# Sine part in one reversed read, output copies of the rear attention on ScalarE

## What was changed

The two half-wide products with the sine table become one over 512 elements, whose input is read with its halves of 32 swapped by a negative step. The sixteen output copies become ScalarE copies, placed behind the weights' copies in ScalarE's order; they leave VectorE's order, where everything else keeps its sequence. The orders of TensorE and GpSimd stay.

```diff
-    "h_cols": [[123], [154], [163], [195]],
-    "square": [[126, 127, 130, 132], [155, 156, 159, 160], [166, 167, 173, 174], [197, 198, 200, 201]],
-    "turned": [[136, 138, 143, 144], [164, 165, 168, 171], [181, 182, 185, 186], [204, 207, 208, 210]],
-    "exp": [[142, 145, 147, 148], [170, 172, 175, 179], [184, 187, 189, 191], [209, 211, 213, 215]],
-    "ptw": [[146, 150, 151, 152], [176, 177, 180, 183], [188, 192, 194, 196], [212, 214, 216, 217]],
+    "h_cols": [[123], [158], [167], [205]],
+    "square": [[126, 127, 130, 132], [159, 160, 163, 164], [170, 171, 177, 178], [209, 210, 212, 213]],
+    "turned": [[136, 138, 143, 144], [168, 169, 172, 175], [187, 188, 193, 194], [216, 219, 220, 222]],
+    "exp": [[142, 145, 147, 148], [174, 176, 179, 184], [192, 195, 197, 199], [221, 223, 225, 228]],
+    "ptw": [[146, 150, 152, 154], [180, 181, 185, 189], [196, 200, 203, 206], [224, 226, 229, 231]],
+    "ot": [[151, 153, 155, 156], [182, 186, 190, 191], [201, 204, 207, 208], [227, 230, 232, 233]],
+    "gelu_table": [[234], [157], [214], [237]],
...
-    "ot": [[180, 181, 183, 185], [228, 232, 236, 239], [252, 254, 256, 257], [286, 289, 290, 291]],
...
@@ -951,6 +951,14 @@
                     act.wait_ge(d["pv"], at(j, "pv", i - 1))
                 A.copy(ptw[:, i % 2], ps[:, bank(j, 2), :].rearrange("p (n q) -> p n q", n=NP)).then_inc(d["ptw"], 1)
 
+            def window_out(j, i):
+
+                act.wait_ge(d["pv"], at(j, "pv", i + 1))
+                if j >= 2 and i == 0:
+                    act.wait_ge(d["wo"], j - 1)
+                A.copy(ot[j % 2][:, :, i * W:(i + 1) * W], ps[:, bank(j, 3), 0:NP * W]
+                       .rearrange("p (n q) -> p n q", n=NP)).then_inc(d["ot"], 1)
+
             def ff_columns(j):
 
                 l = j // 2
@@ -990,6 +998,8 @@
                         window_exp(j, i)
                     for i in placed(s, ACT_AT["ptw"][j]):
                         window_turned(j, i)
+                    for i in placed(s, ACT_AT["ot"][j]):
+                        window_out(j, i)
                     for _ in placed(s, ACT_AT["h_cols"][j]):
                         shifted_columns(j)
                     for i in placed(s, ACT_AT["v_rows"][j]):
@@ -1818,10 +1828,10 @@
                     dve.wait_ge(d["rot"], at(j, "rot", u - 1))
                 V.tensor_tensor(h8(c_part), h8(src), rope_c[l][i][:, t, :].unsqueeze(1)
                                 .to_broadcast([P, 8, W]), ALU.mult)
-                for a, c in ((0, 32), (32, 0)):
-                    last = V.tensor_tensor(h8(s_part)[:, :, a:a + 32], h8(src)[:, :, c:c + 32],
-                                           rope_s[l][i][:, t, a:a + 32].unsqueeze(1).to_broadcast([P, 8, 32]), ALU.mult)
-                last.then_inc(d["parts"], 1)
+                V.tensor_tensor(s_part.rearrange("p (h a d) -> p h a d", h=8, a=2),
+                                src.rearrange("p (h a d) -> p h a d", h=8, a=2)[:, :, ::-1, :],
+                                rope_s[l][i][:, t, :].rearrange("p (a d) -> p a d", a=2).unsqueeze(1)
+                                .to_broadcast([P, 8, 2, 32]), ALU.mult).then_inc(d["parts"], 1)
 
             def squared(j, u):
 
...
-            def window_out(j, i):
-
-                w = WH * (j % 2) + i
-                dve.wait_ge(d["pv"], at(j, "pv", i + 1))
-                if j >= 2 and i == 0:
-                    dve.wait_ge(d["wo"], j - 1)
-                V.tensor_copy(ot[j % 2][:, :, i * W:(i + 1) * W], ps[:, bank(j, 3), 0:NP * W]
-                              .rearrange("p (n q) -> p n q", n=NP)).then_inc(d["ot"], 1)
-
...
-                for i in placed(s, DVE_AT["ot"][j]):
-                    window_out(j, i)
```

More of the change, by code:

```diff
@@ L121 @@
     "s_cols": [[116], [149]],
-    "h_cols": [[123], [154], [163], [195]],
-    "square": [[126, 127, 130, 132], [155, 156, 159, 160], [166, 167, 173, 174], [197, 198, 200, 201]],
-    "v_rows": [[134, 135], [161, 162], [169, 178], [199, 205]],
-    "turned": [[136, 138, 143, 144], [164, 165, 168, 171], [181, 182, 185, 186], [204, 207, 208, 210]],
-    "exp": [[142, 145, 147, 148], [170, 172, 175, 179], [184, 187, 189, 191], [209, 211, 213, 215]],
-    "ptw": [[146, 150, 151, 152], [176, 177, 180, 183], [188, 192, 194, 196], [212, 214, 216, 217]],
-    "gelu_table": [[218], [153], [202], [221]],
-    "f_cols": [[157], [190], [203], [219]],
-    "gelu": [[158], [193], [206], [220]],
+    "h_cols": [[123], [158], [167], [205]],
+    "square": [[126, 127, 130, 132], [159, 160, 163, 164], [170, 171, 177, 178], [209, 210, 212, 213]],
+    "v_rows": [[134, 135], [165, 166], [173, 183], [211, 217]],
+    "turned": [[136, 138, 143, 144], [168, 169, 172, 175], [187, 188, 193, 194], [216, 219, 220, 222]],
[3 more added lines that the diff above has]
+    "gelu_table": [[234], [157], [214], [237]],
+    "f_cols": [[161], [198], [215], [235]],
+    "gelu": [[162], [202], [218], [236]],
 }
@@ L211 @@
     "s_xn": [[121], [177]],
[L212 to L222, removed]
-    "ot": [[180, 181, 183, 185], [228, 232, 236, 239], [252, 254, 256, 257], [286, 289, 290, 291]],
[L224 to L228, removed]
+    "s_rows": [[125], [180]],
+    "s_turn": [[129], [181]],
+    "x3": [[132], [182]],
+    "y_in": [[134], [184]],
+    "squared": [[140, 144, 149, 156], [189, 190, 195, 197], [210, 211, 225, 227], [249, 250, 256, 257]],
+    "parts": [[141, 142, 147, 154], [187, 188, 194, 204], [206, 208, 219, 220], [246, 247, 262, 264]],
+    "inverse": [[146, 148, 151, 158, 159, 161], [191, 193, 198, 199, 201, 203], [213, 214, 215, 228, 229,
+        230], [251, 252, 253, 259, 260, 261]],
+    "normed": [[152, 153, 166, 167], [200, 202, 205, 209], [222, 224, 231, 234], [255, 263, 265, 267]],
+    "max": [[163, 169, 174, 176], [207, 212, 217, 223], [232, 233, 238, 241], [266, 268, 271, 272]],
+    "sums": [[170, 175, 178, 179], [216, 218, 221, 226], [235, 240, 242, 243], [269, 270, 273, 275]],
+    "y_mid": [[183], [236], [248], [276]],
+    "f_moments": [[185], [237], [254], [277]],
+    "f_xn": [[186], [239], [258], [278]],
+    "mlp": [[192], [244], [274], [280]],
+    "y_out": [[196], [245], [279], [281]],
 }
```

## What the kernel has to compute

```python
qkv = shift_token(x) @ wqkv            # 8 heads of 64
q = l2norm(q) * qs;  k = l2norm(k) * ksc
# rotary_xpos; rotate_half(x) = concat(-x2, x1)
q = q * cos * scale + rotate_half(q) * sin * scale
k = k * cos / scale + rotate_half(k) * sin / scale
o = local_attention(q, k, v)           # windows of 64 queries, 128 keys, softmax
x = x + o @ wo
h = layernorm(shift_token(x)) @ w1 + b1
a, g = split(h);  x = x + (a * gelu(g)) @ w2 + b2
```

## Baseline

| what | number |
|---|---|
| median of three runs | 278.2 us (278.18 to 278.42) |
| time of the profiled execution | 278.42 us |
| its span on the slowest core | 276.6 us |
| busy over the span: PE, DVE, ACT, POOL | 243.0, 197.6, 157.8, 152.7 us |
| DVE busy from 190 to 200 us, and from 230 to 240 us | 9.46 and 9.62 us of 10 |
| ACT busy from 200 to 210 us, and from 210 to 220 us | 7.84 and 8.12 us of 10 |
| output copies from 150 us on: to loc_t, to down_w (L1883, DVE) | 8 of 421 ns, 8 of 416 ns |
| a ScalarE copy 128x256 out of PSUM (L977) | 417 ns |
| mean granted clock of TensorE, core 7 | 0.957 |

### One profiled run, no edit

One profiled execution on the slowest core, in us unless ns is written; L12 is line 12 of the kernel. 1 busy time (PEld: TensorE's weight loads), 2 busy tenths in 40 slices (PEclk: granted clock), 3 DMA queues, 4 the chain that ended last, 5 costly groups with the idle time before them and its releaser, 6 DMA issues. The chain is left out here.

```text
span 276.6 us, 5250 instructions; the slowest of 8 cores (271.8 to 276.6 us)
## 1 busy us (share of the span) xinstructions
PE 243.0 (88%) x1727; PEld 181.2 (65%) x1727; DVE 197.6 (71%) x585; ACT 157.8 (57%) x449; POOL 152.7 (55%) x243
## 2 busy tenths in 40 slices
PE   6797999874999999999999979797989999587873
PEld 2464676634768898889867868365668766266653
DVE  2699987797573886675799965799997538975332
ACT  2574568723446454544547594365886971689415
POOL 3599797794337458697665563442591513344130
PEclk9999579997579999999999999999999999999999
DMA  6999910000000000000001000003010000030000
GB/s 135 300 333 334 340 59 2 0 2 0 0 4 1 2 0 0 4 0 0 4 0 39 2 0 2 0 1 76 4 38 2 0 4 0 0 77 4 0 21 19
DMA packets 3515, 12.51 MB, mean 45 GB/s; under 512 B 416, under 2 KB 1696, under 8 KB 2848
## 3 DMA queue, kind: packets, MB, share of 16 engines
q1 hardware_dynamic: 3488, 12.17, 14.8%
HBM read 10.33 MB, written 0.26 MB: 38 GB/s over the span
## 5 line engine op out<-in xcount | busy, mean ns | idle before, releaser
L690 POOL TENSOR_TENSOR low<-low,wqk 128x256 f32<-128x256 f32 (+1 forms) x48 | 34.5, 732 | 29.0 <-PE ps L1140 21.8
L848 ACT ACTIVATE low<-ps 128x256 f32<-128x256 f32 (+1 forms) x48 | 18.4, 383 | 34.0 <-PE ps L1128 22.4
L719 POOL TENSOR_TENSOR qr<-rope_a,rope_b 128x512 f32<-128x512 f32 x16 | 22.4, 1402 | 24.7 <-DVE rope_b L1822 24.7
L1656 DVE SCALAR_TENSOR_TENSOR low<-low,ps 128x256 f32<-128x256 f32 (+1 forms) x48 | 19.9, 416 | 16.9 <-ACT wqk L849 16.5
L1127 PE MATMUL ps<-xt,gate_w 128*128 128x256 f32 (+1 forms) x96 | 30.6, 401 | 0.3 <-DVE low L1656 0.3
L1128 PE MATMUL ps<-xt,up_w 128*128 128x256 f32 (+1 forms) x96 | 29.5, 390 | 0.0
L1140 PEld LDWEIGHTS ps<-down_w,low 128*128 128x128 f32 (+1 forms) x192 | 25.8, 191 | 2.4 <-issue 1.0
L1140 PE MATMUL ps<-down_w,low 128*128 128x128 f32 (+1 forms) x192 | 27.0, 276 | 0.0
L804 ACT ACTIVATE rings<-ps,maxes 128x128 f32<-128x128 f32 x64 | 19.3, 371 | 13.4 <-DVE maxes L1534 12.5
L726 POOL TENSOR_TENSOR rings<-rings,wmax 128x512 f32<-128x512 f32 x16 | 17.0, 1066 | 17.7 <-DVE wmax L1875 17.7
L612 POOL TENSOR_TENSOR rings<-rings,pack_attention 128x512 f32<-128x512 f32 x16 | 20.6, 1288 | 9.0 <-ACT rings L813 8.5
(11 more groups left out here) (260 smaller groups left out, 590.7 us busy)
## 6 DMA issues: line engine op xcount, KB each, us to landing
pack_layer<-in_layer SPq DMA_DIRECT2D x2, 1557.0 KB, 28.3
down_w<-in_down_w SPq DMA_DIRECT2D x1, 1536.0 KB, 20.0
vte<-vt SPq DMA_DIRECT2D x12, 128.0 KB, 2.4
gate_w<-in_gate_w SPq DMA_DIRECT2D x1, 1408.0 KB, 12.5
up_w<-in_up_w SPq DMA_DIRECT2D x1, 1408.0 KB, 16.1
pack_rear<-in_rear SPq DMA_DIRECT2D x1, 840.0 KB, 20.4
pack_attention<-in_attention SPq DMA_DIRECT2D x1, 690.0 KB, 9.2
qr<-in_rope SPq DMA_DIRECT2D x1, 512.0 KB, 21.8
```

Source lines behind the costliest of these rows:

```text
L690: G.tensor_tensor(hid[0:n, k % 2, :], sil[0:n, k % 2, :], up[0:n, k % 2, :], ALU.mult).then_inc(m_hid, 1)
L719: G.tensor_tensor(qr[:, u, :], rope_a[u % 2][:], rope_b[u % 2][:], ALU.add).then_inc(d["rot"], 1)
L1656: V.scalar_tensor_tensor(sil[0:n, k % 2, :], sil[0:n, k % 2, :], 1.0, ps[0:n, k % 2, 0:TH], ALU.add, ALU.mult).then_inc(m_silu, 1)
```

## Measured

Change in run time: +1.0%.

The changed kernel takes 280.53 us (median of 12) against 277.72 us (median of 12) for the kernel before; the ratio is 1.010, 95% interval 1.0074 to 1.0126, so it is 1% slower.

The account below looks back on a forecast made before the run. The prediction took no single engine as the bound where the change acts, but handoffs between engines, with VectorE full only in some stretches. Its terms, -0.5 - 1.2 + 1.0 + 0.35 + 0.8 = +0.4 us, gave 278.6 us, range 276.7 to 280.4.

Parts of the forecast that it names:

- VectorE's relief in its full stretch: Third piece's preparation, VectorE busy 9.61 of 10 us: moving the second piece's four output copies off it gains 1.2 us.
- The sine part: One 0.68 us instruction for a 0.74 us pair; about eight units where VectorE is full, gaining 0.5 us at most.
- The first square behind the third piece's last copy: Fourth piece's start on ScalarE: square waits behind the copy, cosine part 0.8 to 1.1 us later; 1.0 us in the sum.
- The second piece's gelu behind one copy: Second piece's gelu on ScalarE waits for one output copy, costing 0.35 us.
- The end: Fourth piece: copy behind the last evacuation delays last values 0.4 us, copy ahead of last exponentials as much; 0.8 us.

## Review

### Why the prediction was wrong

**The main cause.** The copies moved to ScalarE cost 2.2 us by themselves (136.6 us from the first cosine part to the last output add, against 134.4 us before), because ScalarE does its work in one fixed order, and a copy that waits there for TensorE's values, or only takes its own 0.38 us, holds back work behind it that other engines need. With three of the sixteen copies moved by one place in ScalarE's order, and nothing taken off it, 1.0 us came back; with the second piece's four copies back on VectorE, 0.6 us. The rest, some 0.5 us at the second piece's gelu and the fourth piece's columns, is read from the traces and was not tested by a run. The Trainium skill, page TensorE: Matmul & The Clock Gate, section "Architectural detail: the array is 16× 32×32, not 1× 128×128", says "ACT/DVE are strict FIFO". The trace agrees, since the input of the fourth piece's first square was ready, but ScalarE first idled 0.95 us for the copy's values and squared 0.27 us after the copy's start.

**VectorE's relief in its full stretch (the step that failed).** The prediction took 1.2 us off for the second piece's four output copies, since VectorE was busy for 9.61 of 10 us there. Measured, this stretch gave a loss: the second piece's outputs were summed 0.50 us late, where the third piece had been 0.16 us early 4 us before. VectorE did get ahead (the third piece's second unit was scaled 0.55 us early), but 2.1 us later it idled 0.59 us for ScalarE's exponentials of the second piece's last window, which now stood behind a copy and were 0.23 us late, and later 1.03 us for TensorE's scores. TensorE waited 0.69 us for a copy that was now on ScalarE, and the evacuation behind that copy came 0.48 us late. With these four copies alone back on VectorE the end came 0.60 us earlier. A full engine was taken for the bound; in the same ten microseconds ScalarE was busy for 7.84 us and TensorE for 8.78 us, and the waits between them, not VectorE's load, set the pace.

**The sine part**, expected at 0.06 us a unit and at most 0.5 us: the price of a unit was right, a row of 0.68 us for a pair of 0.74 us. The sum took the whole 0.5 us off; alone the sine part gave 0.28 us.

**The first square behind the third piece's last copy**, expected to put the cosine part 0.8 to 1.1 us late: the mechanism was right, the size too high. The square was expected some 0.5 us behind the copy's start and stood 0.27 us behind it. It came 0.9 us later than the columns it depends on, but the cosine part only 0.56 us, as the copy no longer stood ahead of it on VectorE; and at the sum of the third piece's outputs 0.36 us of that were left. With the copy put behind it, the square came 0.9 us earlier in the trace.

**The second piece's gelu behind one copy**, expected 0.35 us: 0.27 us. One place of the same kind was missed: the copy ahead of the fourth piece's columns (its transposed input), another 0.24 us.

**The end**, expected 0.8 us for the copies ahead of the last exponentials and ahead of the last values: the delay grows by 0.69 us between the last cosine part and the sum of the outputs.

**The clock, not thought of at all.** In ten of fourteen cores the changed kernel ran 3.4 us at a granted clock of 0.50 (1.2 GHz, the lower of two levels) about 104 us after the first cosine part, and those cores ended 0.4 to 1.3 us later than the four at full clock. TensorE is busy just ahead for 2.24 of 4 us. Four filler products in that wait raised it to 3.06 us, and none of eight cores fell. The same page of the Trainium skill, section "What's actually happening", says that the clock follows how busy the array has been recently; the fillers agree. The kernel before is also busy for 2.24 of 4 us at that spot and did not fall. It has 0.35 us less of waiting some 6 us ahead of it (0.62 against 0.97 us, the wait behind the fourth piece's late first square), but that alone does not tip the clock: with the reordered copies this wait is 0.56 us, and still one of four cores fell; with the second piece's four copies back on VectorE three of eight fell. What in the shifted work does tip it stays open.

**The sum.** The forecast was 0.4 us over a median of 278.2 us from three runs, so 278.6 us, with an upper end of 280.4 us; measured were 280.53 us, 2.8 us over the median of twelve, 277.72 us. From the first cosine part on, a core at full clock lost 1.87 us and one with the lower clock 2.4 to 3.2 us, which encloses the 2.8 us, since the time is that of the slowest core. The direction was right. Core 7 before against core 5 after, at full clock, the loss of 1.99 us is made up in the order of the work of: 0.50 lost up to the sum of the second piece's outputs, where the relief of 1.2 and the sine part's 0.5 were to be gained; 0.27 at the gelu; 0.24 at the columns; 0.36 left of the square; 0.69 at the end, less 0.07 on the way there. The relief counted as a gain and the clock left out make most of the difference.

### What to carry to other kernels

Before moving an instruction to a less busy engine, look at what stands behind it in that engine's order, and what it has to wait for: a copy of 0.38 us on an engine with time to spare cost up to 0.9 us for the work behind it. Put it into a wait the engine already has; here one place further forward or back was worth a third of a microsecond a copy on average. A share of 96% busy does not make an engine the bound: count a relief only up to the next instruction that waits for another engine. When a change delays things ahead of a sparse stretch of TensorE, read the granted clock of every core after it, not of one.

### What the runs showed of the hardware

- The same copy out of PSUM, 128x256 in float32, took a median of 374 to 378 ns on ScalarE and 420 to 424 ns on VectorE; single ones took up to 447 ns on ScalarE.
- Reading the halves of 32 in reverse cost VectorE nothing: 512 elements took 680 ns with the swap (sine part) and 680 ns without (cosine part).
- Eight cores running one program begin the rear part up to 5.6 us apart, and then keep step within 0.3 us; the fall of the granted clock to 0.50 for 3.4 us takes some cores of an execution and not others, and so a change's loss differs from core to core of one run.
